# Causal masks written by tiles of 64 by 64, and the first two batches of context and the weights prepared inside the attention

## The chip, the cores and the metric

The kernel runs on one core of a Trainium2 chip. The metric is the device time of one execution in microseconds (us). The time before is 1580.57 us, the median of three runs (1580.33 to 1586.63).

## The reference, cut to what matters

The input x has 8 batches of 512 tokens with 256 channels. Four sublayers are added to it one after the other, each on the layer norm of what stands before it. The first is the one that the change touches:

```python
qkv = x @ Wqkv_w.T + Wqkv_b                       # 16 heads of 16 channels
ctx = causal_attn(q, k, v)                        # softmax over the tokens up to the own one
q2 = conv1d(ctx, conv_w, 3 taps, padding 1) + conv_b
ctx2 = causal_attn(q2, k, v)
out = ctx2 @ out_w.T + out_b
```

Then come a mixture of eight experts, a second attention whose scores are exp(-distance squared), and the experts again. Everything is float32.

## The kernel before, in words

The stages follow each other, each in a block of its own: `project_qkv`, `attention` (attn1), `convolve`, `attention` (attn2), `project_out`, `mix_experts`, `distance_attention`, `mix_experts`. A block ends with a barrier of all engines. Between them stand tensors in HBM: q, k, v, the weighed sums of the heads (`weighed`), and one over the sums of the softmax (`inverse`). Products that need the precision of float32 are made of three passes of fp32r, so that each operand is split into a high and a low part (`split_weights` at L243; `Context.take_hi` at L889 and `take_lo` at L894).

**The attention** (L547) works on 32 groups, one for each batch and each four of its heads. Two heads lie in partitions 0 to 63 and two in 64 to 127. So each score matmul uses 48 or 49 rows of one half of TensorE's rows and all its 128 columns, and two run at a time, one in each half. A group has ten units of 512 columns for the scores whose maximum is taken (`max_scores` L758, read by VectorE at L696) and ten for the scores that are exponentiated (`exp_scores` L771, read by ScalarE at L670). `units` (L784) issues one of each kind together: first the scores of both, and then the two masks of both. In step i TensorE makes the exponent units of group i and the maximum units of group i+2. Steps 30 and 31 have exponent units alone, and ahead of step 0 stand two groups of maximum units alone. The units of a pair lie in different halves of the rows, and the next pair has them exchanged.

The causal mask is added by TensorE itself. `hide` (L751) multiplies a stationary piece of `sh.pick`, 64 rows by 128 columns, with a moving mask of 64 rows. `pick` is the unit matrix in one half of its columns and zero in the other, so that part 0 or 1 reaches partitions 0 to 63 or 64 to 127 of the output and adds zero to the others. One of the two parts (`LATER` L456, `EARLIER` L457) is 128 columns wide for each diagonal block, the other 64. Units 0, 1, 4 and 5 have one diagonal block, and the other six have two. I call the first kind A (512 columns in one matmul), units 2, 3, 6 and 7 kind B (384 and 128 columns), units 8 and 9 kind C (256 and 256).

After units 2, 5 and 8 TensorE weighs the values of the group before (`weigh` L797, line L805): 128 rows and 32 columns for each head, the four heads side by side in the columns. Ahead of unit 3 it turns the shifts (`turn_shift` L744, line L749). Three banks of PSUM serve each kind of unit (`bank_of` L459), and unit u+3 waits until unit u has been read. ScalarE copies the weighed sums out (`take_pv` L660, line L665) ahead of the exponentials of unit 9.

**Queues.** SP issues the loads of q, k and v for later groups, the shifts and the stores of the weighed sums in an order written out by hand (L602 to L637). POOL issues the small DMAs that turn the sums of a finished batch into `inverse` (L641 to L653), and at its end waits for all stores.

**Convolution and projection** (`convolve` L901, `project_out` L1046) each take a `Context` (L843): `load` (L861) issues four DMAs for a batch, `multiply` (L882, POOL) makes the ratio of two tiles, `take_hi` (L889, ScalarE) and `take_lo` (L894, VectorE) split it. The loads of batches 0 and 1, the split of the weights and the zeroed edges of the convolution (L940) are all at the head of the block. `load_last_sums`, `invert_last` and `store_last` (L870 to L880) make the last batch's `inverse`; SP then issues the load of batch 2, and in the projection the load of the experts' weights before it (L1074). `recycle_semaphores` (L104) is a barrier that clears used semaphores; it stands ahead of `distance_attention` (L1707).

Of the kernel before, what the change touches and what calls it, by code (L numbers as in the profile page):

```python
# [5 lines left out]
ALU = mybir.AluOpType  # L6
# [6 lines left out]
P = 128  # L13
# [239 lines left out]
def project_qkv(nc, sh, x, w, b_qk, b_v, heads, conv_w, out_w, gate_w):  # L253

    with ExitStack() as ctx:
# [3 lines left out]
        wp = [sb(f"w{i}", [P, KT, 3 * D], F32R) for i in range(2)]  # L259
        bias_qk, bias_v = sb("bias_qk", [P, 2 * KT]), sb("bias_v", [P, D])  # L260
        xt = [[[sb(f"xt{p}{i}{k}", [P, S], F32R) for k in range(KT)] for i in range(2)] for p in range(2)]
# [233 lines left out]
class HeadBuffers:  # L495


    def __init__(self, nc, ctx):
        sb = lambda n: ctx.enter_context(nc.sbuf_tensor(n, [P, PER_TILE, S], F32R))
        self.q, self.k = [sb(f"q{i}") for i in range(RING)], [sb(f"k{i}") for i in range(RING)]  # L500

        self.conv_w = ctx.enter_context(nc.sbuf_tensor("conv_w_raw", [P, KT, TAPS * D], F32))


class HeadLoads:
# [5 lines left out]
    def __init__(self, sh, name, buffers, q_parts, k_parts):  # L511
        self.conv_w = buffers.conv_w
        self.q, self.k, self.q_parts, self.k_parts = buffers.q, buffers.k, q_parts, k_parts
# [33 lines left out]
def attention(nc, sh, name, heads, v_ones):  # L547
# [6 lines left out]
    with ExitStack() as ctx:  # L554
# [4 lines left out]
        block_max = [sb(f"block_max{i}", [P, GH, TT * TT]) for i in two]  # L559
        shift = [sb(f"shift{i}", [P, GH * TT]) for i in two]  # L560
        shift_rows = [sb(f"shift_rows{i}", [GH * TT, P], F32R) for i in two]
        raw = [sb(f"raw{i}", [P, S]) for i in two]
        v = [sb(f"v{i}", [P, TT, GH * 32]) for i in ring]
        probs = [sb(f"probs{i}", [P, UNITS, S]) for i in two]
# [35 lines left out]
        with nc.Block() as block:  # L600
            @block.sync
            def _(sp):  # L602
# [21 lines left out]
                def step(i, r, turn):  # L624
# [15 lines left out]
            def _(pool):  # L640
# [10 lines left out]
                each_group(pool, step, *BY_BATCH)  # L651
                for s, value in weighed + [(s_inverse_out, 16 * (B - 1))]:
# [31 lines left out]
            def _(dve):  # L684
# [48 lines left out]
                each_group(dve, step, *BY_BATCH)  # L733

            @block.tensor
            def _(pe):
# [103 lines left out]
    return weighed  # L840


class Context:  # L843


    def __init__(self, nc, ctx, sh, name, weighed, hi, lo):
        sb = lambda n: ctx.enter_context(nc.sbuf_tensor(f"{name}_{n}", [P, S], F32))
        sem = lambda n: sh.semaphore(f"{name}_{n}")
        self.sh, self.weighed, self.hi, self.lo = sh, weighed, hi, lo
        self.sums = ctx.enter_context(nc.sbuf_tensor(f"{name}_sums", [P, H * S // P], F32))  # L850
        self.inverse = [[sb(f"inverse{p}{k}") for k in range(KT)] for p in range(2)]
        self.ratio = [[sb(f"ratio{p}{k}") for k in range(KT)] for p in range(2)]
        self.s_in = [sem(f"in{p}") for p in range(2)]
        self.s_ratio, self.s_hi, self.s_lo = sem("ratio"), sem("hi"), sem("lo")
        self.s_sums, self.s_inverse, self.s_stored = sem("sums"), sem("inverse"), sem("stored")

    def wait_stores(self, sp):
        for s, value in self.weighed:
            sp.wait_ge(s, value)

    def load(self, sp, b, p):  # L861
        if not is_early(b):
            sp.wait_ge(self.s_lo, KT * (b - 1))
        for k in range(KT):
            groups = self.sh.weighed[bass.ds(NG * b + k * (NG // KT), NG // KT)]
            sp.dma_start(self.ratio[p][k][:, :], groups[:, :, 0].rearrange("g h c t -> (g h) c t")).then_inc(self.s_in[p], 16)
# [889 lines left out]
```

## Time and profile before

| | us |
|---|---|
| median of three runs | 1580.57 |
| the profiled execution's own time | 1579.11 |
| its span, first to last instruction | 1577.4 |
| PE busy | 1390.3 (88%) |
| DVE busy | 980.6 (62%) |
| ACT busy | 773.2 (49%) |
| POOL busy | 198.0 (13%) |

The stages lie at about 0 to 108 us (qkv), 110 to 405 (attn1), 409 to 500 (convolution), 501 to 799 (attn2), 803 to 914 (projection), 914 to 1132 (experts), 1134 to 1380 (distance attention) and from there to the end (experts). In the rows, PE is the matmul side of TensorE and PEld its weight loads, which share one queue. The form 64*128 stands for 64 rows and 128 columns of the array, and is followed by the shape of the moving operand. Ends of matmuls are modelled, so that neighbouring ones seem to overlap; their starts are recorded. The granted clock is 1.00 at 2.4 GHz and 0.50 at 1.2 GHz.

### The profile page before, as it was taken

The numbers are of one execution on the slowest core, as the hardware profiler recorded it, in microseconds if no ns is written. First come the engines' busy times: TensorE is split into PE (matmuls) and PEld (weight loads), VectorE is DVE, ScalarE is ACT, GpSimd is POOL, SyncE is SP. The second block draws the span as 40 slices with busy tenths as digits, with TensorE's granted clock in tenths as the row PEclk, the third lists the DMA queues.
The fourth block names the chain that finished last, engine by engine and source line by source line (L and its number), as shares of the span: only waits on it lengthen the run. The fifth ranks groups of instructions, "written<-read, shape, count | busy, mean of one in ns | idle before, by whom it ended". The sixth has DMA issues, their size and how long they took to land. (4 is left out here: it accounts for less than half of the span.)

```text
span 1577.4 us, 31544 instructions
## 1 busy us (share of the span) xinstructions
PE 1390.3 (88%) x10596; PEld 1027.4 (65%) x10596; DVE 980.6 (62%) x1883; ACT 773.2 (49%) x1279; POOL 198.0 (13%) x216
## 2 busy tenths in 40 slices
PE   5969999999598999999944779999699999689998
PEld 4756666665376656666524658888587778568886
DVE  5757787787124777787526855665666666554444
ACT  2324676677321576776712235555435353345554
POOL 4100000000121000000025420000132221200000
PEclk9986999999798799999957869999899999789999
DMA  8995667674376566666433100000000000000000
GB/s 286 377 379 123 161 152 161 151 155 130 111 287 218 123 154 158 156 155 160 106 122 112 53 27 1 1 0 1 4 0 1 1 0 1 1 9 19 27 27 27
DMA packets 103077, 163.06 MB, mean 103 GB/s; under 512 B 10785, under 2 KB 53409, under 8 KB 101729
## 3 DMA queue, kind: packets, MB, share of 16 engines
q1 hardware_dynamic: 102112, 161.28, 35.5%
q0 software_dynamic: 896, 0.92, 0.3%
q8 instruction: 36, 0.59, 0.2%
q14 instruction: 33, 0.26, 0.1%
HBM read 94.01 MB, written 67.63 MB: 102 GB/s over the span
## 5 line engine op out<-in xcount | busy, mean ns | idle before, releaser
L670 ACT ACTIVATE attn_probs<-bank 128x512 f32<-128x512 f32 x640 | 347.3, 597 | 212.5 <-PE bank L756 210.4
L696 DVE TENSOR_REDUCE attn_block_max<-bank 128x4 f32<-128x512 f32 x640 | 407.0, 678 | 59.6 <-PE bank L756 59.3
L1358 PE MATMUL bank<-xt_sb,ffn_w 128*128 128x512 f32 (+1 forms) x1536 | 374.0, 404 | 5.1 <-POOL ffn_w L1242 5.1
L1358 PEld LDWEIGHTS bank<-xt_sb,ffn_w 128*128 128x128 f32 x1536 | 293.3, 192 | 75.7 <-POOL ffn_w L1242 5.3
L763 PE MATMUL bank<-k,q 48*128 48x512 f32 (+3 forms) x1024 | 313.3, 400 | 18.2 <-PEq L276 11.9
L776 PE MATMUL bank<-q,k 49*128 49x512 f32 (+3 forms) x1024 | 304.4, 373 | 16.5 <-ACT attn_probs L670 14.8
L1302 DVE TENSOR_TENSOR ffn_acc<-ffn_acc,ffn_relu 128x512 f32<-128x512 f32 x224 | 154.2, 691 | 178.8 <-ACT ffn_relu L1264 178.8
L1264 ACT ACTIVATE ffn_relu<-bank,ffn_bias_e,ffn_share 128x512 f32<-128x512 f32 x224 | 174.6, 779 | 151.2 <-PE bank L1358 151.2
L776 PEld LDWEIGHTS bank<-q,k 49*128 49x128 f32 x1024 | 164.7, 193 | 77.1 <-ACT attn_probs L670 58.8
L756 PE MATMUL bank<-later,pick 64*128 64x128 bf16 (+2 forms) x1280 | 203.0, 243 | 0.0
L756 PE MATMUL bank<-earlier,pick 64*128 64x128 bf16 (+2 forms) x1280 | 196.5, 238 | 0.0
L763 PEld LDWEIGHTS bank<-k,q 48*128 48x128 f32 x1024 | 171.0, 198 | 25.5 <-issue 16.0
L805 PE MATMUL bank<-attn_probs,attn_v 128*32 128x512 f32 (+3 forms) x2048 | 182.6, 454 | 0.3 <-issue 0.3
L997 PE MATMUL bank<-conv_c,conv_w 128*128 128x512 f32 x288 | 70.5, 405 | 22.4 <-DVE conv_c L897 22.4
L756 PEld LDWEIGHTS bank<-later,pick 64*128 64x128 bf16 x1280 | 75.0, 100 | 21.6 <-issue 3.6
L805 PEld LDWEIGHTS bank<-attn_probs,attn_v 128*32 128x32 f32 x2048 | 48.1, 110 | 53.0 <-issue 34.7
L756 PEld LDWEIGHTS bank<-earlier,pick 64*128 64x128 bf16 x1280 | 72.3, 98 | 15.4 <-issue 1.5
L997 PEld LDWEIGHTS bank<-conv_c,conv_w 128*128 128x128 f32 x288 | 55.1, 193 | 37.8 <-issue 23.9
L1488 ACT ACTIVATE spare<-spare,dist_k_norm 128x512 f32<-128x512 f32 x32 | 22.9, 717 | 91.6 <-DVE spare L1559 91.6
L647 POOL DMA_DIRECT2D attn_sums<-weighed x14 | 7.7, 550 | 431.7 <-DMA weighed<-attn_raw 431.7
L1679 PE MATMUL bank<-spare 128*128 128x258 f32 x256 | 60.0, 388 | 0.9 <-DVE spare L1547 0.9
L1679 PEld LDWEIGHTS bank<-spare 128*128 128x128 f32 x256 | 48.7, 193 | 9.2 <-issue 1.7
(147 smaller groups left out, 1526.4 us busy)
## 6 DMA issues: line engine op xcount, KB each, us to landing
k<-k_parts SPq DMA_DIRECT2D x128, 192.0 KB, 3.6
q<-q_parts SPq DMA_DIRECT2D x128, 192.0 KB, 4.2
attn_v<-v_ones SPq DMA_DIRECT2D x64, 256.0 KB, 3.7
weighed<-attn_raw SPq DMA_DIRECT2D x64, 256.0 KB, 2.0
q_parts<-qkv_out_parts SPq DMA_DIRECT2D x16, 512.0 KB, 6.0
k_parts<-qkv_out_parts SPq DMA_DIRECT2D x16, 512.0 KB, 5.4
v_ones<-qkv_v SPq DMA_DIRECT2D x8, 1024.0 KB, 7.4
q_parts<-conv_out_parts SPq DMA_DIRECT2D x16, 512.0 KB, 3.5
```

Of the source, the lines that this page charges most:

```text
L670: act.activation(probs[r % 2][:, u, :], exp_bank[bank_of(u)][:, :], ACT.Exp, scale=SCALE).then_inc(s_exp_read, 1)
L696: dve.tensor_reduce(out, blocks, AX.X, ALU.max).then_inc(s_max_read, 1)
L756: return pe.matmul(out, sh.pick[at:at + TILE, half, :], mask, start=False, stop=last, skip_group_check=True)
L763: pe.matmul(max_bank[bank_of(u)][:, c:c + w], q[r][at:at + ROWS, h, qt * P:(qt + 1) * P], k[r][at:at + ROWS, h, 0:w], start=(c == 0), stop ...
L776: pe.matmul(exp_bank[bank_of(u)][:, c:c + w], k[r][at:at + ROWS + 1, h, kt * P:(kt + 1) * P], q[r][at:at + ROWS + 1, h, kt * P:S], start=( ...
L805: mm = pe.matmul(pv_bank[32 * h:32 * (h + 1), kt * P:S], v[r][:, kt, 32 * h:32 * (h + 1)], probs[r % 2][:, u, c:c + S - kt * P], start=(kt ...
L997: mm = pe.matmul(out.banks[u][:, :], wp[wi][:, k, at:at + P], c[p][xi][k][:, t:t + S], start=(t == 0 and i == 0 and k == 0), stop=(t == TA ...
L1264: act.activation((acc[p][m] if e == 0 else relu[m])[:, :], unit_bank[(KT * e + m) % 4][:, :], ACT.Relu, scale=share[:, e:e + 1], bias=bias ...
L1302: dve.tensor_tensor(acc[p][m][:, :], acc[p][m][:, :], relu[m][:, :], ALU.add).then_inc(s_acc, 1)
L1358: mm = pe.matmul(unit_bank[u % 4][:, :], wp[wi][:, k, e, m * P:(m + 1) * P], sh.xt[:, xi, k, bass.ds(S * b, S)], start=(i == 0 and k == 0) ...
L1488: act.activation(probs[:, t, :], probs[:, t, :], ACT.Exp, bias=k_norm[p][:, t:t + 1]).then_inc(s_kernel, 1)
L1679: mm = pe.matmul(out_bank[j % 2][:, 0:VC], probs[:, t, j * P:(j + 1) * P], vw[p][:, t, :], start=(t == 0), stop=(t == TT - 1))
```

## The change

The mask matmuls write only the 64 partitions that they are for, with the 64 by 64 unit matrix as the stationary operand:

```diff
-                    out = bank[:, :].rearrange("p (c t) -> p c t", t=P)[:, diagonal, cols]
+                    out = bank[half * TILE:(half + 1) * TILE, :].rearrange("p (c t) -> p c t", t=P)[:, diagonal, cols]
                     mask = masks[at:at + TILE, mask].unsqueeze(1).broadcast_to([TILE, out.shape[1], out.shape[2]])
-                    return pe.matmul(out, sh.pick[at:at + TILE, half, :], mask, start=False, stop=last, skip_group_check=True)
+                    return pe.matmul(out, sh.pick[at:at + TILE, 0, 0:TILE], mask, start=False, stop=last, skip_group_check=True)
```

A `Context` is made ahead of each attention, and the attention prepares with it what the next stage needs first. Its loads stand in SP's steps 30 and 31, the rest at the ends of POOL's and VectorE's programs:

```diff
+                    if isinstance(i, int) and i >= GROUPS - after.EARLY:
+                        b = i - (GROUPS - after.EARLY)
+                        sp.wait_ge(s_inverse_out, 16 * (b + 1))
+                        after.load(sp, b, b)
...
                 each_group(pool, step, *BY_BATCH)
+                after.pad(pool)
+                for b in range(after.EARLY):
+                    after.multiply(pool, b, b, 0)
...
                 each_group(dve, step, *BY_BATCH)
+                after.split_weights(dve)
+                after.take_early(dve)
```

```diff
+    EARLY = 2
...
+    def split_weights(self, dve):
+
+        dve.wait_ge(self.sh.s_later_w, 48)
+        cuts = [slice(c, c + D) for c in range(0, self.raw.shape[2], D)]
+        for cut in cuts:
+            dve.tensor_copy(self.w[0][:, :, cut], self.raw[:, :, cut]).then_inc(self.s_whi, 1)
+        for n, cut in enumerate(cuts):
+            dve.wait_ge(self.s_whi, n + 1)
+            dve.tensor_tensor(self.w[1][:, :, cut], self.raw[:, :, cut], self.w[0][:, :, cut].bitcast(F32),
+                              ALU.subtract).then_inc(self.s_wlo, 1)
+
+    def take_early(self, dve):
+
+        for b in range(self.EARLY):
+            self.take_hi(dve.tensor_copy, dve, b, b)
+            self.take_lo(dve, b, b)
```

`convolve` and `project_out` lose the same work at their heads (here the convolution's; the projection's is alike), and their steps leave out batch 1 as well as batch 0:

```diff
-                context.wait_stores(sp)
-                context.load(sp, 0, 0)
                 sp.dma_start(bias_sb[:, :], bias).then_inc(s_bias, 16)
-                context.load(sp, 1, 1)
                 context.load_last_sums(sp)
                 context.store_last(sp)
...
-                context.multiply(pool, 0, 0, 0)
-
-                def step(b, p, half, first, last):
-                    if not last:
+                def step(b, p, half, first, last):
+                    if not first and not last:
                         context.multiply(pool, b + 1, 1 - p, half + p)
```

So that the buffers exist during the attention, they become slices of two tensors held throughout (`spare`, and a new `rounded` of fp32r). `project_qkv`, `mix_experts` and `distance_attention` take some of their own buffers, of the same shapes, from the same two tensors, and the attention's `block_max`, `shift` and `shift_rows` move into `HeadBuffers`. Last, the semaphores are recycled at another border:

```diff
         sh.after_attention(ctx)
-        project_out(nc, sh, weighed, out_b, gate_b, expert_w)
-        spare = spare[:, :]
-        mix_experts(nc, sh, "ffn1", expert_b, None, lambda sp: sp.dma_start(
+        project_out(nc, sh, context, out_b, gate_b, expert_w)
+        sh.recycle_semaphores()
+        mix_experts(nc, sh, "ffn1", expert_b, None, spare, rounded, lambda sp: sp.dma_start(
             distance_weights(spare), dist_w.rearrange("(k p) n -> p k n", p=P)).then_inc(sh.s_dist_w, 16))
-        sh.recycle_semaphores()
```

## Rows read from the trace of the kernel before

**Rows 1.** Busy time by stretches: PE, PEld, DVE, ACT, POOL, clock, DMA share, GB/s

```profile
160.00:380.00 220.00, 213.88 (x2714) 135.12 (x2708) 174.57 (x315) 153.52 (x284) 6.71 (x12) 1.00 0.66 157
...
409.50:423.00 13.50, 0.00 (x0) 0.01 (x1) 2.74 (x4) 2.65 (x5) 2.81 (x10) 0.50 0.46 157
803.30:819.90 16.60, 0.03 (x1) 0.06 (x1) 4.76 (x4) 2.12 (x4) 6.00 (x4) 0.50 0.41 136
...
785.00:798.60 13.60, 13.60 (x90) 5.48 (x87) 0.00 (x0) 5.30 (x10) 0.00 (x0) 0.50 0.07 28
...
501.70:532.40 30.70, 29.08 (x179) 20.00 (x178) 22.71 (x39) 7.77 (x14) 0.00 (x0) 0.50 0.43 105
```

**Rows 2.** Timeline of PE, one step of attn1: start us, us, operation, form

```profile
310.80 0.38 PE L776 MATMUL bank<-q,k 49*128 49x256 f32 x1
...
312.17 0.49 PE L776 MATMUL bank<-q,k 49*128 49x512 f32 x1 [0.30 <-ACT attn_probs L670]
312.37 0.50 PE L763 MATMUL bank<-k,q 48*128 48x512 f32 x1
...
313.39 1.06 PE L805 MATMUL bank<-attn_probs,attn_v 128*32 128x512 f32 x8
...
314.60 0.44 PE L776 MATMUL bank<-q,k 49*128 49x384 f32 x1
...
316.17 1.07 PE L805 MATMUL bank<-attn_probs,attn_v 128*32 128x384 f32 x16
317.17 0.44 PE L776 MATMUL bank<-q,k 49*128 49x384 f32 x1
...
318.78 0.42 PE L805 MATMUL bank<-attn_probs,attn_v 128*32 128x256 f32 x4
```

**Rows 3.** Timeline of ACT at the end of attn1

```profile
401.99 0.60 ACT L665 COPY attn_raw<-bank 128x512 f32<-128x512 f32 x1
```

**Rows 4.** Timeline of PE and PEld, neighbours of the same form

```profile
302.25 0.18 PEld L776 LDWEIGHTS bank<-q,k 49*128 49x128 f32 x1 [0.41 <-ACT attn_probs L670]
...
302.36 0.19 PEld L776 LDWEIGHTS bank<-q,k 49*128 49x128 f32 x1
...
302.72 0.22 PE L756 MATMUL bank<-later,pick 64*128 64x128 bf16 x1
...
302.73 0.19 PEld L776 LDWEIGHTS bank<-q,k 49*128 49x128 f32 x1
```

**Rows 5.** Timeline of PE, neighbours of different form, at full clock

```profile
301.54 0.22 PE L756 MATMUL bank<-later,pick 64*128 64x128 bf16 x1
301.68 0.40 PE L805 MATMUL bank<-attn_probs,attn_v 128*32 128x256 f32 x1
...
1306.63 0.20 PE L1036 MATMUL bank<-ident,dist_gate_rows 8*128 8x8 f32 x1
1306.76 0.48 PE L1679 MATMUL bank<-spare 128*128 128x258 f32 x1
```

**Rows 6.** Timeline of PE in steps without maximum units

```profile
397.82 0.51 PE L776 MATMUL bank<-q,k 49*128 49x384 f32 x3
...
398.82 0.53 PE L805 MATMUL bank<-attn_probs,attn_v 128*32 128x384 f32 x4
```

**Rows 7.** Timeline of PE, neighbours of different form, at half clock

```profile
528.79 0.31 PE L756 MATMUL bank<-earlier,pick 64*128 64x128 bf16 x1
529.03 1.08 PE L805 MATMUL bank<-attn_probs,attn_v 128*32 128x512 f32 x4
```

**Rows 8.** Timeline of DVE, groups of maximum units ahead of attn2's steps

```profile
509.25 0.22 DVE L701 TENSOR_REDUCE attn_shift<-attn_block_max 128x16 f32<-128x64 f32 x1
...
517.53 0.22 DVE L701 TENSOR_REDUCE attn_shift<-attn_block_max 128x16 f32<-128x64 f32 x1
```

**Rows 9.** Timeline of POOL at the heads of convolution and projection

```profile
418.87 2.67 POOL L886 TENSOR_TENSOR conv_in_ratio<-conv_in_ratio,conv_in_inverse 128x512 f32<-128x512 f32 x2 [9.09 <-DMA conv_in_inverse<-inverse]
...
835.88 2.67 POOL L886 TENSOR_TENSOR proj_in_ratio<-proj_in_ratio,proj_in_inverse 128x512 f32<-128x512 f32 x2 [11.27 <-DMA proj_in_inverse<-inverse]
```

More of the change, by code:

```diff
@@ L502, in __init__ @@
         self.conv_w = ctx.enter_context(nc.sbuf_tensor("conv_w_raw", [P, KT, TAPS * D], F32))
+        small = lambda n, s, d=F32: [ctx.enter_context(nc.sbuf_tensor(f"{n}{i}", s, d)) for i in range(2)]
+        self.block_max, self.shift = small("block_max", [P, GH, TT * TT]), small("shift", [P, GH * TT])
+        self.shift_rows = small("shift_rows", [GH * TT, P], F32R)
 class HeadLoads:
@@ L544, in load_early, with __init__ @@
             self.load(sp, 0, i)
-def attention(nc, sh, name, heads, v_ones):
+ROUNDED = 2 * KT * TAPS * D + 8 * (S + 2)
+class ContextBuffers:
+    def __init__(self, spare, rounded):
+        at = KT * TAPS * D
+        self.w = [rounded[:, i * at:(i + 1) * at].rearrange("p (k n) -> p k n", k=KT) for i in range(2)]
+        tiles = [rounded[:, a:a + S + 2] for a in range(2 * at, ROUNDED, S + 2)]
+        self.c = [[tiles[4 * p + 2 * i:4 * p + 2 * i + KT] for i in range(2)] for p in range(2)]
+        rows = [spare[:, a:a + S] for a in range(0, 8 * S, S)]
+        self.inverse, self.ratio = [rows[0:2], rows[2:4]], [rows[4:6], rows[6:8]]
+        self.sums = spare[:, 8 * S:8 * S + H * S // P]
@@ L554, in attention @@
+def attention(nc, sh, name, heads, v_ones, after):
     with ExitStack() as ctx:
@@ L901, in convolve @@
-def convolve(nc, sh, weighed, raw, bias, heads):
+def convolve(nc, sh, context, bias, heads):
     with ExitStack() as ctx:
@@ L959, in step @@
                     out.high(act, b, 0)
-                    if not last:
-                        context.take_hi(act, b + 1, 1 - p)
+                    if not first and not last:
+                        context.take_hi(act.copy, act, b + 1, 1 - p)
                     out.high(act, b, 1)
@@ L976, in step @@
                     out.low(dve, b, 0)
-                    if not last:
+                    if not first and not last:
                         context.take_lo(dve, b + 1, 1 - p)
@@ L1043, in keep, with project_out @@
                         self.banks[1][:, 0:TT * NE].rearrange("p (t e) -> p t e", e=NE)).then_inc(self.s_kept, 1)
-def project_out(nc, sh, weighed, bias, gate_b, experts):
+def project_out(nc, sh, context, bias, gate_b, experts):
     with ExitStack() as ctx:
@@ L1090, in step @@
                 def step(b, p, half, first, last):
-                    if not last:
+                    if not first and not last:
                         context.multiply(pool, b + 1, 1 - p, half + p)
@@ L1109, in step @@
                 def step(b, p, half, first, last):
-                    if not last:
-                        if not first:
-                            act.wait_ge(s_made, 2 * b)
-                        context.take_hi(act, b + 1, 1 - p)
+                    if not first and not last:
+                        act.wait_ge(s_made, 2 * b)
+                        context.take_hi(act.copy, act, b + 1, 1 - p)
                     if not is_early(b):
@@ L1139, in step @@
                                           ALU.add).then_inc(s_added, 1)
-                    if not last:
+                    if not first and not last:
                         context.take_lo(dve, b + 1, 1 - p)
@@ L1406, in distance_attention @@
         bias_sb, ones = sb("bias", [P, 3 * KT]), sb("ones", [P, P])
[L1407 removed]
+        early = [rounded[:, n * S:(n + 1) * S] for n in range(ROUNDED // S)]
+        qk = [[[early[8 * p + 4 * i + u] if 8 * p + 4 * i + u < len(early) else sb(f"qk{p}{i}{u}", [P, S], F32R)
+                for u in range(2 * KT)] for i in range(2)] for p in range(2)]
         xs = [[sb(f"x{i}{k}", [P, S], F32R) for k in range(KT)] for i in range(2)]
```

198 lines of the change are left out of this document (87 added, 111 removed).

## The prediction

> **What bounds the kernel now.** I read the busy time by stretches first. In the 220 us in which attn1 runs evenly, TensorE is busy 213.9 us at full clock, VectorE 174.6 and ScalarE 153.5 [rows 1]. Both attentions together take some 600 us of the span, so what an edit does to one of their 64 groups counts 64 times. Next comes TensorE's timeline over one step [rows 2]. Unit 9 starts at 310.80. The next one starts behind the weighing that begins at 318.78 and takes 0.57 (its two rounds of 256 columns and the seam), at 319.35. So a step takes 8.55 us. It consists of five stretches: from 310.80 to the first weighing at 313.39 (units 9, 0, 1, 2), that weighing and the turn to 314.60, units 3 to 5 to 316.17, a weighing to 317.17, and units 6 to 8 to 318.78. Only the first holds a real wait: unit 1 starts at 312.17, 1.37 behind unit 9, and was released by ScalarE [rows 2], which has to copy the weighed sums (0.60, [rows 3]) before it makes the exponential of unit 9 (about the same again), whose bank unit 1 takes. Elsewhere TensorE sets the pace itself.
>
> Last I looked at the seams between neighbours. Where the form stays, the next weight load starts while the last mask still streams: 302.73 against 302.72 [rows 4]. Where the form changes, it does not. From the last mask (128 columns, 0.053 us at 2.4 GHz) to the weighing, 64*128 to 128*32, are 0.14 us [rows 5], so 0.09 lie empty after the stream. The other pair changes only the rows, 8*128 to 128*128, and shows 0.13 us behind a matmul of 8 columns. At half clock the first seam takes 0.24 us [rows 7]: 0.107 for the stream and 0.13 empty.
>
> **The masks.** The score matmuls stay at 48 or 49 rows and 128 columns, and the masks become 64*64. Thus each pair of units changes the form twice, scores to masks and masks to scores. No row shows exactly the change 64*128 to 64*64. The bounds are nothing (the array treats the narrower piece as the same form) and 0.09 each way, as in both pairs of [rows 5]. I take 0.09, because every change of form in the rows has it, also the one in a single dimension. The Trainium skill has this as a rule (TensorEngine Tiling (Array Packing), Key Properties): changing the tiling mode drains TensorE, other tiles of one mode do not. By that rule the sum stands as below, and by its opposite it is the second rival's.
>
> The narrower weight loads have to be priced too. A load of 128 columns takes 0.107 (302.25 to 302.36, [rows 4]), so I take 0.053 for 64; the lower bound is 0.013, about what separates scores and masks now. The two parts of a mask now go to different columns and can stream together, so the wider one counts.
>
> A unit then lasts: weights 0.107, scores 0.213 for 512 columns, empty 0.09, weights 0.053, mask 0.053 for one diagonal block or 0.107 for two, empty 0.09. That is 0.61 for kind A and 0.67 for kind C. Kind B has two score matmuls, of which the one with 128 columns ahead hides only half of the second load, 0.05 more: 0.72. Against the stretches of [rows 2]:
> - Units 3 to 5 (B, A, A): 1.94 against 1.57, +0.37.
> - Units 6 to 8 (B, B, C): 2.11 against 1.61, +0.50. The old figures are so short because the half that is done runs its next scores while the other half streams masks; a drain forbids that.
> - Units 9, 0, 1, 2: units 9 and 0 take 1.28 and fit under the 1.37 that ScalarE's chain holds unit 1 back anyway. VectorE holds the maximum unit 1 until 312.37 now, and 0.06 longer with unit 9's mask later. Then A and B, 1.33: 313.76 against 313.39, +0.37.
> - The weighings keep one change before and one behind them, as now: 0.
>
> That is +1.24 us a step, to about 9.8. ScalarE (0.6 a unit) and VectorE (under 0.7, ten units and two small ones in the 79% of a step that it is busy, [rows 1]) stay behind TensorE's 0.61 to 0.72, and have the weighings to catch up.
>
> Steps with both kinds of units are 30 in each attention, and 1.3 of these run at half clock (below): 57.4 × 1.24 = **71 us**.
>
> Steps 30 and 31 have exponent units alone. Units 3 to 5 take 1.00 [rows 6], because neighbouring units lie in different halves and run together. With the drains they take 0.66 + 0.61 + 0.61 = 1.88. The same count over all ten units gives +2.4 a step, somewhat more at the half clock at which attn2 ends [rows 1]: four steps, **11 us**.
>
> The heads of both attentions run at half clock, for attn2 until 532.4 [rows 1]. A group of maximum units takes 8.28 there [rows 8]. New lengths at half clock: kind A 0.213 + 0.427 + 0.13 + 0.107 + 0.107 + 0.13 = 1.12, B 1.33, C 1.24, together 12.3 for four, four and two. Two such groups give +8.0, step 0 by the same lengths about +3, the start of step 1 +0.4: 11 each, **22 us**.
>
> Sum for the masks: 104 us more. With the lower bound for the weight loads it is 20 us less; with half of the drains, some 45 less.
>
> **The preparation.** Now TensorE stands idle for 13.5 us at the head of the convolution and 16.6 at the head of the projection [rows 1], waiting for four DMAs (batch 0 comes to POOL at 418.87, [rows 9]), POOL's 2.67 and the splits. The change moves these loads to steps 30 and 31. Of batch 0 all is done in time. The weights' six operations on VectorE (0.4 to 0.7 each, some 3.3 us; two of them for the projection) lie where VectorE has nothing left to do, and cost nothing. But the block now ends only when batch 1 is done as well, and its four issues on SP (0.64 each) stand behind the store of group 30. That store follows the copy at 401.99 [rows 3] and is out by 402.9. Batch 1 is issued until 405.5. Batch 0 reached POOL at 418.87 with its four issues made in the 2.6 us from 409.5 on, 6.7 behind the last; so batch 1 lands at about 412.2, is multiplied by 414.9 and split by 416.6; with the 1.5 that the barrier takes, the convolution starts at 418.3 instead of 423.0, 4.7 earlier. The store of group 31 comes 3 us behind that of group 30 and is just not held up by the four issues; where they take longer, the end is later by what is missing. Late next is batch 2: its load still waits for the last sums, their reciprocal and store. It would be ready at about 439.5, where TensorE gets to it at 436.6. So the convolution keeps about 3 us. In the projection batch 1 comes out at about 810 instead of 819.9, but batch 2, which reaches POOL at 835.88 now [rows 9], behind the experts' weights, comes only 4 to 5 us earlier: 5. Together **-8 us**. The bounds are +3 (the prepared batch 1 later than the old head) and -23 (batch 2 early too, so that all of the 10 and 13 us not taken by barriers is won).
>
> The recycling is a barrier at one border instead of another, and the buffers keep their shapes: 0, ±2.
>
> **The sum** against the profiled execution's own 1579.1: + 71 + 11 + 22 - 8 = 1675. The median of the runs stands 1.5 higher, so I predict 1677 us. A difference of 0.5%, 8 us, is about what a measurement of this kernel can tell from none.
>
> **Rivals.**
> 1. *The clock falls in the attention.* With gaps in every unit TensorE does the same work in longer time. The rows show that its clock depends on that: attn2 ran its last 13.6 us at half clock with exponent units and weighings alone [rows 1], and the heads stay at half clock through dense maximum units until the first weighing. Against it: the weighings stay, every 3 us. Where it falls, a step costs 12.3 for its units, 5 for the weighings and the turn, 17.5 against 9.8. A seventh of the 57 steps gives +60, 1737; half of them +220, near 1900. Chance 0.27.
> 2. *No drain, faster.* If 64*64 counts as the same form as 64*128, nothing stands between scores and masks, the four pieces stream together, and the six pairs of two blocks in a step end up to 0.05 earlier: 0.2 to 0.3 a step, 13 us. With the 8 us above: 1560. For it speaks that masks of two halves run side by side already [rows 4]; against it, the seams of [rows 5]. It decides at under 0.01 us of gap. That pieces of 64 by 64 are four independent tiles is also in the Trainium skill (TensorEngine Tiling (Array Packing), 64×64 Mode). Chance 0.11.
> 3. *A drain one way only, or half as long,* for instance since the masks' rows are those of the scores: about 1625. Chance 0.05.
> 4. *The change does not do what it says:* the assembler gives the masks the full width anyway, and only the preparation counts: 1573. Chance 0.04.
>
> The forecast has 0.53; its own range, from the lower price of the loads to a short fall of the clock at the ends, is 1645 to 1715. The range over the cases is 1635 to 1850: it takes in the forecast and most of rival 1, and leaves out the worst of the clock and the faster side. Faster 0.12, same 0.03, slower 0.85.
>
> **What would show it.** In the trace after, the masks read 64*64; from the last score to a mask's weight load 0.09 lie empty, and again from the mask to the next load, which no longer starts beside it. A step takes 9.8 us, units 3 to 5 take 1.94, a group of maximum units at half clock 12.3. The step's first stretch grows by less than its four units do. Convolution matmuls start about 13 us behind the last weighing instead of 18, and the second batch ends the preparation. I am wrong if the seam is closed (rival 2), or if the clock row shows halves amid the attention (rival 1).

## The result, and the profile after

The changed kernel takes 2021.42 us (median of 4 runs, 2021.09 to 2024.40), against 1583.45 for the kernel before in the same session (median of 4). The ratio is 1.277, with a 95% interval of 1.273 to 1.281. The forecast was 1677 with a range up to 1850: the direction was right, the size was not, and the time lies beyond the range.

The first thing to read is the page's row of slices. Each digit is a fortieth of the span, the granted clock in tenths:

```profile
span 2020.0 us, 31549 instructions
...
PE   6979999999997999999999998468999799978999
...
PEclk9955555555555975555555555688999899988999
```

PE is busy in nine tenths or more of nearly every slice of both attentions, and its clock is at half in all that lie wholly in them. Before, the clock row had nines in most of them. The busy times by stretches, with the columns of [rows 1], say the same in numbers:

```profile
106.00:145.00 39.00, 31.21 (x134) 15.71 (x134) 20.83 (x37) 4.72 (x8) 0.00 (x0) 0.50 0.59 176
160.00:380.00 220.00, 220.00 (x1461) 91.57 (x1462) 102.37 (x171) 90.97 (x153) 3.48 (x6) 0.50 0.33 85
...
740.00:1240.00 500.00, 500.00 (x3241) 210.15 (x3239) 230.90 (x383) 204.55 (x343) 7.88 (x22) 0.50 0.31 81
```

In the 220 us from 160 on TensorE counts as busy all the time, and yet starts 1461 matmuls where it started 2714 before [rows 1]. The clock is 0.50 from 106.3 us for 532.5 us, and from 727.5 for 525.7 us. It does not fall in the attention: it never rises. In the kernel before it rose at 143.3 and 532.4 us, during the first weighing of step 1 and 1.5 us behind it. The rows of the kernel before (same columns; in the first attention, and in the second), then the first of these weighings in PE's timeline:

```profile
107.00:143.00 36.00, 28.01 (x174) 19.78 (x174) 22.02 (x39) 7.76 (x13) 0.00 (x0) 0.50 0.67 199
143.50:409.00 265.50, 253.01 (x3190) 158.46 (x3186) 196.21 (x354) 183.65 (x339) 7.78 (x14) 1.00 0.60 145
502.00:532.30 30.30, 28.68 (x178) 19.80 (x177) 22.45 (x39) 7.76 (x13) 0.00 (x0) 0.50 0.42 102
532.50:785.00 252.50, 244.22 (x3091) 153.70 (x3093) 195.30 (x352) 177.94 (x329) 7.56 (x14) 1.00 0.61 149
```

```profile
141.71 1.83 PE L805 MATMUL bank<-attn_probs,attn_v 128*32 128x512 f32 x8
```

TensorE's timeline of one step after, from turn to turn (start, duration, operation, form):

```profile
309.76 0.38 PE L859 MATMUL bank<-ident,shift 128*16 128x128 f32 x1
310.07 0.69 PE L886 MATMUL bank<-q,k 49*128 49x384 f32 x1
...
311.26 0.79 PE L886 MATMUL bank<-q,k 49*128 49x512 f32 x1
...
311.98 0.31 PE L866 MATMUL bank<-earlier,pick 64*64 64x128 bf16 x1
...
312.23 0.79 PE L886 MATMUL bank<-q,k 49*128 49x512 f32 x1
...
313.20 1.93 PE L915 MATMUL bank<-attn_probs,attn_v 128*32 128x384 f32 x16
315.06 0.69 PE L886 MATMUL bank<-q,k 49*128 49x384 f32 x1
...
325.59 0.38 PE L859 MATMUL bank<-ident,shift 128*16 128x128 f32 x1
```

The masks read 64*64, so the change does what it says. A step takes 15.83 us (309.76 to 325.59) where it took 8.55. Units 4 and 5 take 0.97 each (311.26 to 312.23 to 313.20), and units 3 to 5 take 3.13 (310.07 to 313.20) against 1.57. In 60 steps of both attentions 7.28 more make 437 us, which is nearly all of the difference of the spans (2020.0 less 1577.4, 442.6). What remains is the heads and last steps, longer by some 25, and the rest of the kernel, shorter by about 19.

### The profile page after: what moved, and what is told of

It is laid out like the page before. It is cut to its first block and busy times, and to the rows that moved or that the text cites. A ratio compares the mean times of both kernels' runs of the same rounds, so it can differ in the third digit from the quotient of the medians.

```text
span 2020.0 us, 31549 instructions
## 1 busy us (share of the span) xinstructions
PE 1869.1 (93%) x10596; PEld 1115.4 (55%) x10596; DVE 1019.9 (50%) x1895; ACT 803.0 (40%) x1267; POOL 199.0 (10%) x224
## 3 DMA queue, kind: packets, MB, share of 16 engines
q1 hardware_dynamic: 102112, 161.28, 26.7%
## 5 line engine op out<-in xcount | busy, mean ns | idle before, releaser
L804 DVE TENSOR_REDUCE block_max<-bank 128x4 f32<-128x512 f32 x640 | 440.5, 688 | 360.5 <-PE bank L866 358.5
L873 PE MATMUL bank<-k,q 48*128 48x512 f32 (+3 forms) x1024 | 534.1, 596 | 15.5 <-PEq L278 12.5
L886 PE MATMUL bank<-q,k 49*128 49x512 f32 (+3 forms) x1024 | 506.4, 569 | 0.0
L886 PEld LDWEIGHTS bank<-q,k 49*128 49x128 f32 x1024 | 263.5, 301 | 168.7 <-issue 97.2
L915 PE MATMUL bank<-attn_probs,attn_v 128*32 128x512 f32 (+3 forms) x2048 | 314.2, 737 | 0.0
L1278 ACT ACTIVATE spare<-bank,ffn_bias_e,ffn_share 128x512 f32<-128x512 f32 x256 | 199.1, 779 | 190.0 <-PE bank L1372 164.8
L1316 DVE TENSOR_TENSOR spare<-spare 128x512 f32<-128x512 f32 x224 | 154.3, 691 | 175.7 <-ACT spare L1278 175.6
L866 PE MATMUL bank<-later,pick 64*64 64x128 bf16 (+2 forms) x1280 | 240.4, 333 | 0.0
L866 PE MATMUL bank<-earlier,pick 64*64 64x128 bf16 (+2 forms) x1280 | 239.8, 332 | 0.0
L1372 PE MATMUL bank<-xt_sb,rounded 128*128 128x512 f32 (+1 forms) x512 | 162.5, 399 | 0.0
```

The lines of the kernel that those rows point to most:

```text
L804: dve.tensor_reduce(out, blocks, AX.X, ALU.max).then_inc(s_max_read, 1)
L866: return pe.matmul(out, sh.pick[at:at + TILE, 0, 0:TILE], mask, start=False, stop=last, skip_group_check=True)
L873: pe.matmul(max_bank[bank_of(u)][:, c:c + w], q[r][at:at + ROWS, h, qt * P:(qt + 1) * P], k[r][at:at + ROWS, h, 0:w], start=(c == 0), stop ...
L886: pe.matmul(exp_bank[bank_of(u)][:, c:c + w], k[r][at:at + ROWS + 1, h, kt * P:(kt + 1) * P], q[r][at:at + ROWS + 1, h, kt * P:S], start=( ...
L915: mm = pe.matmul(pv_bank[32 * h:32 * (h + 1), kt * P:S], v[r][:, kt, 32 * h:32 * (h + 1)], probs[r % 2][:, u, c:c + S - kt * P], start=(kt ...
L1278: act.activation((acc[p][m] if e == 0 else relu[m])[:, :], unit_bank[(KT * e + m) % 4][:, :], ACT.Relu, scale=share[:, e:e + 1], bias=bias ...
```

## The experiments

All ratios are against the kernel before, run on the same chip. Its own median was 1577.93 beside the first four runs, 1579.40 beside the next four and 1582.36 beside the last four.

### The two halves of the change, alone

`masks_only` is the kernel before with the first hunk of the change and nothing else:

```diff
-                    out = bank[:, :].rearrange("p (c t) -> p c t", t=P)[:, diagonal, cols]
+                    out = bank[half * TILE:(half + 1) * TILE, :].rearrange("p (c t) -> p c t", t=P)[:, diagonal, cols]
-                    return pe.matmul(out, sh.pick[at:at + TILE, half, :], mask, start=False, stop=last, skip_group_check=True)
+                    return pe.matmul(out, sh.pick[at:at + TILE, 0, 0:TILE], mask, start=False, stop=last, skip_group_check=True)
```

`prep_only` is the changed kernel with these lines put back.

> The kernel before with the masks as 64 by 64 pieces and nothing of the preparation. Theory (the masks alone keep the clock at 0.50 through both attentions): about 2036 us, that is the kernel after plus the 10 to 17 us that the preparation gives; clock 0.50 from 106 us to the end of attn1 and again in attn2, a step 15.8 us. Rival (the preparation or the moved buffers have to do with the clock): near 1680 us, clock 1.00 in the steps, a step 9.5 to 9.8 us.

> The kernel after with the masks as 64 by 128 pieces again, so the preparation alone. Theory: clock 1.00 in both attentions as before, and the idle time at the heads of convolution and projection shorter by 7 to 10 us each, of which 8 to 17 us arrive in the total: 1563 to 1573 us, ratio to before 0.990 to 0.995. Rival (the clock at the attention's end or the wait for batch 2 eats it): 1578 to 1583 us.

`masks_only` took 2042.13 us, ratio 1.294 (1.289 to 1.298); the clock is 0.50 through both attentions and a step takes 15.83. `prep_only` took **1561.49**, ratio 0.990 (0.9875 to 0.9923), with steps of 8.55. So the masks alone cost some 460 us. All the rest of the change gains 16 us on the kernel before (1561 against 1578), and 21 on the kernel with the narrow masks (2021 against 2042, though these two are of different sessions). The preparation on its own beats both kernels, the one before by 1%, and by a little more than I had expected of it (1563 to 1573).

Its trace shows why the gain is larger than forecast. The timelines of `prep_only` at the end of attn1, first SP's queue (the first and last of batch 1's four loads, and the store of the last group), then POOL (the products of batches 1 and 2), then PE (the first convolution matmul):

```profile
403.54 0.59 SPq L615 DMA_DIRECT2D spare<-weighed  x1
...
405.45 0.59 SPq L617 DMA_DIRECT2D spare<-inverse  x1
406.32 0.34 SPq L716 DMA_DIRECT2D weighed<-attn_raw  x1
```

```profile
412.60 2.84 POOL L635 TENSOR_TENSOR spare<-spare 128x512 f32<-128x512 f32 x2 [4.19 <-DMA spare<-inverse]
432.33 2.74 POOL L635 TENSOR_TENSOR spare<-spare 128x512 f32<-128x512 f32 x2 [16.89 <-DMA spare<-inverse]
```

```profile
417.58 2.04 PE L1023 MATMUL bank<-rounded 128*128 128x512 f32 x4 [11.98 <-PEq L701]
```

Batch 1 is issued until 406.04 and reaches POOL at 412.60, 6.6 behind it (forecast 6.7); the first convolution matmul starts at 417.58 (forecast 418.3). It stands 11.98 behind the attention's last matmul, where it was 17.97. I had taken most of this back because batch 2 would be late. It comes to POOL 4.1 earlier, counted from the attention's end (26.7 against 30.8), and the convolution is hardly longer for it (75.1 against 74.9): of the 6.0, all but 0.2 stays. The projection starts 10.7 earlier and its matmuls last 2.7 longer (96.4 against 93.7), so it keeps 8.1 (forecast 5). Moving the recycling of the semaphores gains little: the border behind the first experts, which lost it, is 1.8 shorter, but the border behind the projection, which got it, 1.3 longer (3.9 against 2.6). The rest of the gain lies where I had priced nothing: the two stages of experts are 1.6 and 1.4 shorter. Together 17.4, as much as the spans differ by. Why the experts became shorter (0.7 to 0.8%; some of their buffers are now slices of the tensors held throughout) was not tried, and stays open.

### Is it the rise, or the holding, of the clock?

`after_burn` is the changed kernel with 40 dense matmuls at the start of step 1 of each attention, into the bank of the weighed sums, before it is used:

```diff
+                    if isinstance(i, int) and i == 1:
+                        for _ in range(40):
+                            pe.matmul(pv_bank[:, 0:TILES * P], sh.later[:, :],
+                                      sh.pick[:, :, :].rearrange("p j m -> p (j m)"), start=True, stop=True)
```

> The kernel after with 40 dense matmuls of 128 rows, 128 columns and 256 moving columns (8.5 us at half clock) ahead of step 1 of each attention; their sums go into the bank of the weighed values and are overwritten. Theory (the steps at full clock carry themselves, only the way up is missing): the clock rises at step 1 and stays, a step 9.5 to 9.8 us, total 1680 to 1700 us. Rival (the steps with the narrow masks can't hold full clock): the clock rises at step 1 and falls within a few steps, total 2000 to 2045 us. The step at full clock can be read in either case.

It took **1670.13 us**, ratio 1.058 (1.054 to 1.062), 10 less than the theory's 1680. Eighty matmuls that compute nothing take 351 us off the changed kernel. Its busy times by stretches:

```profile
151.20:444.00 292.80, 289.87 (x3137) 141.26 (x3135) 208.65 (x362) 195.72 (x329) 8.35 (x22) 1.00 0.52 129
444.70:461.80 17.10, 17.00 (x83) 6.77 (x85) 2.06 (x4) 6.65 (x12) 2.71 (x2) 0.50 0.30 103
588.20:881.00 292.80, 289.89 (x3135) 141.00 (x3132) 206.81 (x358) 196.34 (x330) 7.91 (x22) 1.00 0.52 128
```

Once up, the clock stays up for 293 us among the same narrow masks and the same changes of form. It falls about 18 us ahead of the end of each attention, where the steps have exponent units alone; in the kernel before the first attention kept it to its end. But for its extra matmuls this kernel is the one that I had forecast, and its timeline of PE shows the forecast's units at full clock:

```profile
302.19 0.28 PE L859 MATMUL bank<-ident,shift 128*16 128x128 f32 x1
302.39 0.44 PE L886 MATMUL bank<-q,k 49*128 49x384 f32 x1
...
303.11 0.50 PE L886 MATMUL bank<-q,k 49*128 49x512 f32 x1
303.11 0.50 PE L873 MATMUL bank<-k,q 48*128 48x512 f32 x1
303.54 0.24 PE L866 MATMUL bank<-earlier,pick 64*64 64x128 bf16 x1
303.54 0.24 PE L866 MATMUL bank<-later,pick 64*64 64x128 bf16 x1
303.54 0.21 PE L866 MATMUL bank<-earlier,pick 64*64 64x64 bf16 x1
303.55 0.21 PE L866 MATMUL bank<-later,pick 64*64 64x64 bf16 x1
303.71 0.50 PE L886 MATMUL bank<-q,k 49*128 49x512 f32 x1
...
304.32 1.07 PE L915 MATMUL bank<-attn_probs,attn_v 128*32 128x384 f32 x16
...
311.90 0.28 PE L859 MATMUL bank<-ident,shift 128*16 128x128 f32 x1
```

The step takes 9.71 (forecast 9.8), units 3 to 5 take 1.93 (302.39 to 304.32; forecast 1.94), kind B 0.72 (forecast 0.72), kind A 0.60 (303.11 to 303.71; forecast 0.61). Of kind A, 0.43 go from the scores to the masks and 0.17 from the masks to the next scores. Behind the mask's stream of 0.053 so stand 0.12 in which nothing starts, where the old masks had the next load start beside them [rows 4]. The drain is there, in both directions.

`late_narrow` asks the same without extra matmuls. It is the kernel before with the narrow masks from step 2 on, by a switch that `hide` reads; `early_narrow` has the switch the other way round, and so the narrow masks ahead of step 2 alone:

```diff
+                narrow = [False]
...
+                    narrow[0] = not (isinstance(i, int) and i < 2)
                     pe.wait_ge(s_shifted[r], 16 * (turn + 1))
```

> The kernel before, with the 64 by 64 masks in steps 2 to 31 of each attention and the 64 by 128 masks in the groups ahead and in steps 0 and 1. Theory (the changes of form only prevent the rise of the clock): it rises at about 143 and 532 us as before, since nothing before that moment differs, and holds through the changed steps of 9.7 us; 56 steps times 1.16 and 11 for the last steps make about 1655. Rival (full clock is held only with steps as dense as before, and the 40 matmuls of the earlier run did more than raise it): it falls soon after step 2, steps of 15.8, about 1980 to 2000.

> The kernel before, with the 64 by 64 masks in the groups ahead and in steps 0 and 1 of each attention, and the 64 by 128 masks from step 2 on. Theory: the clock doesn't rise while the masks change the form, and rises with one of the first weighings behind step 2. The two groups ahead cost 2 to 2.7 us each more, steps 0 and 1 about 3 and 7 more, a part of step 2 at half clock 6: some 20 for each attention, about 1615 to 1620. Rival (it is the start of an attention that decides, and a clock that has not risen there does not rise later): half clock through both attentions with steps of some 14 us, over 1850.

`late_narrow` took 1661.65, ratio 1.052 (1.048 to 1.055), `early_narrow` 1604.13, ratio 1.015 (1.012 to 1.019). Busy times by stretches, `late_narrow` first, then `early_narrow` with the weighing behind which its clock rose:

```profile
146.50:432.00 285.50, 282.71 (x3078) 137.86 (x3076) 203.40 (x352) 193.66 (x327) 7.79 (x14) 1.00 0.53 131
```

```profile
107.00:168.00 61.00, 53.32 (x280) 25.43 (x280) 30.73 (x52) 14.32 (x24) 0.00 (x0) 0.50 0.50 143
168.50:424.00 255.50, 244.47 (x3080) 153.44 (x3078) 189.45 (x342) 177.72 (x328) 7.78 (x14) 1.00 0.58 145
```

```profile
166.03 1.93 PE L810 MATMUL bank<-attn_probs,attn_v 128*32 128x512 f32 x8
```

With narrow masks only behind the rise, the clock rises at 146 us (and at 576 in the second attention) and is held, in steps of 9.70. With narrow masks only ahead of it, the three weighings of step 1 pass without a rise, and it comes at 168.4, just behind the weighing at 166.03, the first among wide masks. The forecasts of the theory were off by 7 and 11 us, those of the rival by over 240. So it is the rise at the start of an attention that the narrow masks endanger, and a rise that was missed can still come later.

### What in the narrow masks keeps the clock down?

`no_masks` leaves the mask matmuls out (no causal mask is applied), so that there are no changes of form inside the units, and less to stream. `masks_full` makes them of 128 rows and 128 columns, which change the form as often as 64*64 does but use the whole array. `masks_thrice` issues each 64*64 mask three times. In the last two a hidden score gets its large negative number two or three times. The masks of `masks_full`, and then those of `masks_thrice` (against `masks_only`):

```diff
-                    mask = masks[at:at + TILE, mask].unsqueeze(1).broadcast_to([TILE, out.shape[1], out.shape[2]])
-                    return pe.matmul(out, sh.pick[at:at + TILE, half, :], mask, start=False, stop=last, skip_group_check=True)
+                    mask = masks[:, mask].unsqueeze(1).broadcast_to([P, out.shape[1], out.shape[2]])
+                    return pe.matmul(out, sh.pick[:, half, :], mask, start=False, stop=last, skip_group_check=True)
```

```diff
-                    return pe.matmul(out, sh.pick[at:at + TILE, 0, 0:TILE], mask, start=False, stop=last, skip_group_check=True)
+                    for n in range(3):
+                        mm = pe.matmul(out, sh.pick[at:at + TILE, 0, 0:TILE], mask, start=False,
+                                       stop=last and n == 2, skip_group_check=True)
+                    return mm
```

> The kernel before without its mask matmuls: the causal mask is left out, so all tokens of the diagonal blocks count. No change of form and no drain between scores, but 22% less streamed in a step. Theory (the empty time of the drains keeps the clock down): the clock rises in step 1 as before and the total is 1480 to 1560 us, set by VectorE's ten readings a step. Rival (the mask work that the narrower pieces no longer do on the array keeps it down): the clock stays at 0.50 through the attentions, 1700 us or more.

> The kernel before, with the masks as 128 rows by 128 columns, so that they change the form as often as 64 by 64 does, but use the whole array; the mask is then added twice, which hides the same scores. The masks of the two halves can't run side by side any more, 0.16 us for a pair with one diagonal block and 0.32 with two at full clock. Theory (the empty time at each change of form keeps the clock from rising, whatever the width): 0.50 through both attentions, steps of 18 us or more, over 2100. Rival (the clock stayed low because the 64-column masks use half of the columns): it rises as before, steps of 10.5 to 11, about 1700 to 1725.

> The kernel before with the 64 by 64 masks, each issued three times (the same scores are hidden). The changes of form stay as many as in the changed kernel, and the pieces as narrow, but their streams are longer: about as long as those of the 128 by 128 masks together, with which the clock rose. Theory (what TensorE streams in the time decides, and the changed kernel streams too little beside its empty time): the clock rises near 155 us and near the same place in the second attention, steps of 11.2 at full clock, about 1760. Rival (what decides is how much of the array works: the narrow pieces use half of the columns at a time on each half of the rows): it stays at 0.50, steps of 19, about 2240.

`no_masks` took 1544.01 in its one run, which is 34 less than before, for less work. The clock rises later than before (155.7 and 541.4 us), and is less steady: it falls for 6.8 us at 244.5, for 13.7 at 340.0, and several times more, and comes back each time. So less work streamed, even without a single narrow mask, made the rise later in both attentions. `masks_full` took 1766.26, ratio 1.118 (1.115 to 1.121): here I had expected half clock throughout, over 2100. The clock rose at 159.4 and 644.1 and stayed up. Its busy times by stretches:

```profile
107.00:159.00 52.00, 43.70 (x179) 22.35 (x179) 24.79 (x45) 7.76 (x13) 0.00 (x0) 0.50 0.50 145
160.00:507.00 347.00, 342.11 (x3177) 189.51 (x3175) 210.70 (x352) 202.31 (x340) 8.08 (x22) 1.00 0.43 110
```

So the theory that a drain in every unit keeps the clock down whatever else TensorE does fell. It left two candidates: the half of the columns that a narrow piece leaves unused, and how much streams in between. `masks_thrice` keeps the narrow pieces and streams them for longer. Its busy times, and the first matmul behind a pause:

```profile
166.00:265.00 99.00, 97.16 (x1580) 49.72 (x1580) 62.44 (x104) 55.91 (x95) 1.86 (x3) 1.00 0.44 114
266.00:276.00 10.00, 5.96 (x52) 2.50 (x52) 1.38 (x2) 1.79 (x3) 0.00 (x0) 0.50 0.33 84
277.00:412.00 135.00, 133.13 (x2163) 68.09 (x2163) 86.37 (x144) 76.43 (x129) 3.22 (x6) 1.00 0.44 114
```

```profile
267.76 0.79 PE L779 MATMUL bank<-q,k 49*128 49x512 f32 x1 [4.55 <-issue]
```

It rises, at 163.4 and 692.5 us. In the first attention it falls twice, for 10.2 us at 265.8 and for 17.1 at 412.6, each time during a pause of TensorE (4.55 us up to 267.76, and 4.77) that the profile puts down to no other engine; in the second it holds to the last steps. It took 1844.39, ratio 1.166 (1.162 to 1.170), more than the 1760 expected: the step is 11.47 and not 11.2, the steps around the two pauses are some 22 longer, and the heads at half clock are longer than I had counted. But the rival's 2240 is far off. Thus more work in the same narrow pieces, behind the same number of changes, brings the clock up: what was missing is streamed work beside the empty time. Two things in the narrow masks take it away. Their four pieces stream side by side where the wide ones took turns, and the drains add time in which nothing streams. Which of the two does more was not tried, and neither was how the chip measures its activity.

### How much of the narrow masks does it take?

`narrow_one` has the narrow form only in units with one diagonal block (4 of the 10 pairs), `narrow_two`, with `blocks == 1`, only in those with two (6 of 10):

```diff
+                    blocks = len(range(TT)[diagonal])
+                    wide = blocks == 2
```

> The kernel before with the 64 by 64 masks in the units with one diagonal block alone (4 of the 10 pairs), the old ones in the other 6. Theory (it is a matter of the share of empty and thinly used time): with 4 of 10 pairs the clock rises, perhaps later than at 143 us, and steps of about 9.0 make some 1605. Rival (the change of form inside the units stops the rise however seldom it comes): 0.50 through both attentions, over 1900.

> The kernel before with the 64 by 64 masks in the units with two diagonal blocks alone (6 of the 10 pairs). Theory: nearer to the changed kernel, the rise comes later than in the run with 4 pairs or not at all; if it comes, steps of about 9.3 and some 1625 to 1640; if not, steps of 15 to 15.5 and about 1990. Rival (a single first weighing decides, whatever the units around it are): the rise at the place of the kernel before.

| narrow pairs of 10 | run | time, us | step at full clock | clock rises at | half clock at the head of attn2 |
|---|---|---|---|---|---|
| 0 | before | 1577.9 to 1582.4 | 8.55 | 143.3, 532.4 | 30.7 |
| 4 | narrow_one | 1617.25 | 8.94 | 148.2, 561.2 | 37.5 |
| 6 | narrow_two | 1659.73 | 9.21 | 152.5, 637.2 | 99.0 |
| 10 | masks_only | 2042.13 | none | never | to the end |

Busy times of `narrow_two` in the second attention:

```profile
538.50:637.00 98.50, 98.50 (x633) 48.45 (x632) 54.39 (x90) 35.78 (x60) 0.57 (x1) 0.50 0.36 90
637.50:869.00 231.50, 227.29 (x2622) 119.17 (x2620) 171.66 (x301) 158.41 (x279) 7.01 (x13) 1.00 0.58 138
```

The same program, with the same steps, rose with step 1 in one attention and several steps later in the other. So the change of form does not work like a switch. As far as two attentions for each kernel can tell, the rise gets later and less sure with the number of narrow pairs, until at ten it doesn't come. The two runs of `narrow_two`, 1652 and 1667 us, had mean clocks of 0.909 and 0.897, so they differ in this as well. Both ratios, 1.022 (1.019 to 1.026) and 1.049 (1.044 to 1.054), stand on two runs each. The theory had 1605 and at most 1640: it was short in both, and right that the rise comes later with six pairs than with four.

### Two tries to gain more

`prep_burn` puts 40 such matmuls ahead of the first groups of `prep_only`'s attentions, to have the clock up from the start. `prep_split` moves the product and the split of batch 1 from the end of the attention to the heads of convolution and projection:

```diff
-                for b in range(after.EARLY):
-                    after.multiply(pool, b, b, 0)
+                after.multiply(pool, 0, 0, 0)
...
-                after.take_early(dve)
+                after.take_early(dve, 0)
...
+                context.multiply(pool, 1, 1, 0)
...
                 context.invert_last(dve)
+                context.take_early(dve, 1)
```

> The changed kernel with the old 64 by 128 masks, and 40 matmuls of 256 columns into the unused bank of the weighed sums ahead of the first groups of each attention, while the loads are on their way. Theory (any dense stretch raises the clock, and what follows holds it): it rises before or in the first group and is held, so the groups ahead and steps 0 and 1 run at full clock: some 8 us for the groups and 5 to 8 for the steps saved in each attention, less the part of the 4 to 8 us of extra matmuls that the wait for the loads doesn't hide: about 1545, against 1561. Rival (maximum units alone do not hold full clock): it falls again at once, about 1570.

> The changed kernel with the old 64 by 128 masks, and of batch 1 only the loads stay in the attention: its product and its split move to the heads of convolution and projection, on the same engines, behind the last reciprocal. Theory (the second batch ends the block, as the trace shows, and TensorE waits for it without need): convolution and projection start 4 to 6 us earlier each, and batch 2, whose chain begins at the block's head, comes earlier by as much: 1550 to 1555 against 1561.5. Rival (batch 1 or 2 is then late, and TensorE waits behind batch 0 for what it won): 1560.

`prep_burn` took 1574.12, ratio 0.997 (0.995 to 0.998), some 11 to 13 us more than `prep_only`; a miss for the theory. Busy times by stretches:

```profile
119.20:125.60 6.40, 6.11 (x47) 4.11 (x44) 4.01 (x7) 0.00 (x0) 0.00 (x0) 1.00 0.38 99
126.00:156.00 30.00, 28.32 (x189) 19.34 (x189) 20.20 (x35) 9.56 (x16) 0.00 (x0) 0.50 0.37 81
```

The clock rises in the extra matmuls and falls 6.8 us later: groups of maximum units alone don't hold it, while steps with both kinds do. And the extra matmuls were hidden by nothing: the first group starts at 120.90 instead of 113.55. `prep_split` took 1560.46, ratio 0.987 (0.985 to 0.990), which can't be told from `prep_only`; the theory's 1550 to 1555 was missed, and the rival's 1560 came. In its trace the convolution starts 9.4 behind the attention instead of 12.0, but the projection, which starts about as far behind (10.1 and 10.3), is 4.1 longer; there TensorE waits 5.1 us instead of 1.8 for VectorE's first sums, which stand behind the moved split.

## Why the prediction was wrong, point by point

- **The drain: right.** Scores to masks and back each cost an empty time at full clock, 0.60, 0.72 and 0.65 for the three kinds against 0.61, 0.72 and 0.67.
- **+1.24 a step at full clock: right,** as `after_burn` shows: 9.71, which is +1.16. But it is not the changed kernel, and that its time of 1670 lies so near the forecast's 1677 is in part luck. Against the kernel before, its steps add 67 us (71 forecast), the ends of the attentions 16 (11), the heads 23 (22, but 13 of these are the extra matmuls), and the rest of the kernel is 18 shorter (8).
- **The step that failed: 1.3 of the steps at half clock.** For "Steps with both kinds of units are 30 in each attention, and 1.3 of these run at half clock" I took the place of the rise over from the trace of before, as if it belonged to step 1, and gave no reason for it. The runs showed that it hangs on what TensorE streams around it. The head at half clock was in the rows [rows 1], and I priced the longer units in it (+22) but did not ask whether the rise behind them would still come. All 60 steps ran at half clock: 437 us in place of 71. The direction came as forecast, but what I gave as its reason, 1.24 us more in a step, is the smaller part.
- **Rival 1 had the right cause and the wrong shape.** It had a chance of 0.27, and its sign, halves of the clock amid the attention, came. But it let a clock that is up fall for part of the steps, "a seventh" or half of them. `after_burn` and `late_narrow` show that it does not fall once up, but for the last steps. For the changed kernel it was all 60 steps or, with the clock once up, few of them, and the range ended between the two, at 1850. Its own evidence, that the heads stay at half clock through dense maximum units until the first weighing, spoke for a rise that hangs by little. Its step of 17.5 was too long: 15.83 measured.
- **Lengths at half clock: too long.** Up to the first weighing the heads grew by 7.5 and 7.9 us, where I had 11 each. Kind A takes 0.97 against 1.12, B 1.18 against 1.33, C 1.08 against 1.24, and a group of maximum units 10.98 against 12.3: the calculation of the shifts stands at 125.33 and 136.31 in VectorE's timeline, where it was 8.28 apart [rows 8]:

```profile
125.33 0.22 DVE L809 TENSOR_REDUCE shift<-block_max 128x16 f32<-128x64 f32 x1
136.31 0.22 DVE L809 TENSOR_REDUCE shift<-block_max 128x16 f32<-128x64 f32 x1
```

  From the load of the scores to that of the masks go 0.73 in kind A (0.77 forecast), from there to the load of the next scores 0.24 (0.34 forecast). The mask's stream is 0.107 of this and the empty time of [rows 7] 0.13, so that nothing is left for the load of 64 columns, which I had priced at 0.107.
- **The preparation: -8 forecast, -17.4 measured** (`prep_only`). The chain of batch 1 was right to within 1 us; mis-sized were what the convolution gives back (0.2, not 1.7), what the projection keeps (8 instead of 5), and the recycling and the new buffers (-3.5 instead of 0 ± 2).
- **Rivals 2 to 4 fell.** The seam is open both ways, and the masks read 64*64.

## What to carry to other kernels

Where a stretch of the trace begins at half clock, look up what TensorE was doing when the clock rose, and treat this as a step of the kernel that an edit ahead of it can lose: its price is every step until it comes, which can be a few (the 99 us at half clock of `narrow_two`) or all. In this kernel it was lost by an edit that makes TensorE stream less in the same time, by concurrency and by empty time, though each mask became cheaper. Take a change apart before you judge it: here one half cost some 460 us and hid a gain of 17.

## What the runs showed of the hardware

- TensorE can stay at 1.2 GHz for 525.7 us while the profile has it busy for 500.00 us of 500 within them. The Trainium skill (TensorE: Matmul & The Clock Gate, Part 1: The HAM clock gate) has the throttled state as the default and activity as what releases it, and warns of pauses. By this rule a TensorE without a recorded pause would be let up. The trace disagrees if activity is the profile's busy time, in which the empty times at the changes of form are counted. It would agree if activity left them out; no run here shows this by itself.
- The two levels have a memory: the work that does not raise the clock in the changed kernel (steps of 15.83 us at half clock) holds it at full (`late_narrow`, 286 us; `after_burn`, 293 us). `prep_burn` shows the limit of that: 6.8 us at full clock, of which the last 5 with maximum units alone. A pause ends it too: in `masks_thrice` the clock falls in pauses of 4.55 and 4.77 us.
- In both attentions of the ten kernels that had wide, long or no masks somewhere ahead of the rise, and no extra matmuls, the clock first rose during one of the long weighings (1.86 us at half clock) or at most 2 us behind its end. The weighings stand only 4 to 5 us apart there, so this suggests that the rise hangs on them, but doesn't show it.
- Four mask pieces of 64 by 64 in the four corners of the array start within 0.01 us of each other, at 303.54 to 303.55 (`after_burn`).
